# Vision tower on one core: block-diagonal values by DMA instead of block-diagonal probabilities, and another order of issues

**Profiler page.** How to read it: one execution, slowest core, us unless ns; L and a number is a source line. 1 busy time by engine, 2 the same in 40 slices (tenths; PEclk the granted TensorE clock), 3 DMA queues, 4 the chain that set the end, 5 groups by cost and what they waited for, 6 DMA issues and landing times.

```text
span 285.0 us, 6144 instructions
## 1 busy us (share of the span) xinstructions
PE 237.1 (83%) x2276; PEld 219.4 (77%) x2276; DVE 192.1 (67%) x577; ACT 133.5 (47%) x308; POOL 136.4 (48%) x160
## 2 busy tenths in 40 slices
PE   0987979699999999866851299999999999999920
PEld 0876878598989898755740199999999999999920
DVE  4142562557777779896677168798989898989500
ACT  1021535072727574725414065758584848482310
POOL 7010304131727174755434033386868686856264
PEclk9999999799999999995775589999999999999985
DMA  6923185312242524251111664447566483303033
GB/s 204 341 78 90 28 255 184 94 25 73 81 163 77 169 79 163 83 177 40 38 37 65 235 189 149 188 154 220 188 187 220 155 259 118 39 2 41 0 39 39
DMA packets 14758, 35.38 MB, mean 124 GB/s; under 512 B 3397, under 2 KB 7434, under 8 KB 12682
## 3 DMA queue, kind: packets, MB, share of 16 engines
q1 hardware_dynamic: 11402, 30.66, 32.0%
q0 software_dynamic: 3328, 4.34, 8.2%
HBM read 25.00 MB, written 7.90 MB: 115 GB/s over the span
## 4 chain that ended last, share of the span: by engine, by line
PE 62%; SPq 11%; DVE 9%; DMA 7%; issue 4%; ACT 3%; POOL 3%; POOLq 1%; ACTq 0%
PE psum L823 6%; PE psum L992 6%; PE psum L994 6%; PE psum L993 5%; PE psum L1009 5%; PE psum L1010 5%; PE psum L1011 5%; SPq L239 5%; PE psum L857 4%; PE psum L844 4%; PE psum L803 3%; DMA b_sb<-in_b 3%; PE psum L880 3%; PE psum L870 2%; POOL out L394 2%
## 5 line engine op out<-in xcount | busy, mean ns | idle before, releaser
L337 POOL TENSOR_TENSOR w_lo<-w_sb,w_hi 128x512 fp32r<-128x512 f32 x32 | 43.0, 1435 | 32.4 <-ACT w_hi L418 32.4
L394 POOL DMA_INDIRECT out<-yr,back x24 | 38.2, 1590 | 19.0 <-issue 9.7
L528 ACT ACTIVATE psum<-psum,b_sb 128x270 f32<-128x270 f32 x64 | 28.2, 446 | 36.7 <-PE psum L994 35.8
L328 POOL TENSOR_TENSOR rstd<-var,half 128x1 f32<-128x1 f32 x24 | 14.1, 588 | 59.8 <-DVE var L580 31.6
L992 PE MATMUL psum<-x_hi,w_hi 128*128 128x270 f32 x128 | 38.1, 298 | 1.6 <-issue 1.6
L1009 PE MATMUL psum<-hid_hi,w_hi 128*128 128x270 f32 x128 | 37.6, 294 | 0.0
L994 PE MATMUL psum<-x_hi,w_lo 128*128 128x270 f32 x128 | 37.4, 292 | 0.0
L993 PE MATMUL psum<-x_lo,w_hi 128*128 128x270 f32 x128 | 37.4, 292 | 0.0
L1010 PE MATMUL psum<-hid_lo,w_hi 128*128 128x270 f32 x128 | 36.8, 288 | 0.0
L1011 PE MATMUL psum<-hid_hi,w_lo 128*128 128x270 f32 x128 | 36.8, 288 | 0.0
L771 DVE CAST hid_hi<-psum 128x270 fp32r<-128x270 f32 x64 | 27.8, 434 | 10.0 <-ACT psum L528 10.0
(11 more groups left out here) (138 smaller groups left out, 515.8 us busy)
## 6 DMA issues: line engine op xcount, KB each, us to landing
w_sb<-in_w SPq DMA_DIRECT2D x16, 1024.0 KB, 5.3
x_sb<-in_xh SPq DMA_DIRECT2D x8, 384.0 KB, 3.9
xbuf<-empty SPq DMA_DIRECT2D x8, 260.0 KB
xg<-xbuf SPq DMA_DIRECT2D x8, 260.0 KB
kblk<-kT SPq DMA_DIRECT2D x64, 32.0 KB, 2.0
out<-h_sb SPq DMA_DIRECT2D x8, 128.0 KB
wt_sb<-in_wt SPq DMA_DIRECT2D x1, 768.0 KB, 5.8
wk_sb<-in_wk SPq DMA_DIRECT2D x1, 512.0 KB, 7.5
```

What stands on the lines that cost most here:

```text
L337: pool.tensor_tensor(w1_lo[:, e % 2, c], w1_sb[:, e % 2, c], w1_hi[:, e % 2, c], ALU.subtract).then_inc(w1_split, 1)
L394: pool.indirect_dma_start(out=out[:, :], out_offset=bass.IndirectOffsetOnAxis(ap=back[0:n, e % 2, t:t + 1], axis=0), in_=yr[0:n, e % 2, t, ...
L528: act.activation(h, h, ACT.Gelu_apprx_tanh, bias=b1_sb[:, e, j:j + 1]).then_inc(h_done, 1)
```

**Old kernel.**

- time, median of 3 runs: 287.63 us
- the profiled execution's own time: 287.1 us
- its span: 285.0 us
- TensorE matmul busy, share of the span: 237.1 us, 83%
- VectorE: 192.1 us, 67%
- ScalarE: 133.5 us, 47%
- GpSimd: 136.4 us, 48%
- granted TensorE clock, mean: 0.924
- chain that ended last: TensorE / Sync queue / VectorE / DMA: 62% / 11% / 9% / 7%

**Computes.**

```python
# x: 64 images of 3x64x64 -> 16 tokens each (patches of 16x16), N = 1024 tokens, D = 256; all float32
h = patchify(x) @ tok_W.T + tok_b
h = h + attn(layernorm(h))
h = h + moe(layernorm(h))

def attn(x):                      # 16 heads, head size 16; attention is within one image (16 tokens)
    Q1, Q2 = split(x @ Wq); K1, K2 = split(x @ Wk); V = x @ Wv
    lamb = exp(sum(lq1 * lk1)) - exp(sum(lq2 * lk2)) + LAMBDA_INIT
    attn = softmax(Q1 K1' * scaling) - lamb * softmax(Q2 K2' * scaling)
    return layernorm((attn @ V) @ Wo) * gamma + beta

def moe(x):                       # 8 experts, the best 2 of each token, gates renormalised,
    ...                           # at most 269 slots an expert, taken in order of the tokens
    y = gelu(x @ W1[e] + b1[e]) @ W2[e] + b2[e]
```

**Modification.** The mask, the spread probabilities `pw`, and their sixteen transposes and four copies go. Compact probabilities are transposed in two blocks of 128x128, and one ScalarE copy puts them into `pz` (pairs of images, with zeros between). The values of a group go from PSUM to `v_sb`, by one DMA to `vpass` in DRAM, and in the next round by eight DMAs to their own places in the zeroed `vblk`. The weighted values now come out token by token (`o_sb`), and two more transposes bring them back to columns (`oT`). The sum of the two halves of the probabilities moves from GpSimd to VectorE. Of the eight key DMAs the even ones are issued by Sync and the odd ones by ScalarE; the zero-fills are spread over rounds 0, 1, 2 and 3, behind the keys and values of the round. In the order of VectorE and TensorE, the embedding of group t+2 moves ahead of the close of routing.

```diff
@@ -58,6 +57,7 @@
         xbuf = nc.dram_tensor("xbuf", (SLOTS + K * N, ROW), F32, kind="Internal").ap()
+        vpass = nc.dram_tensor("vpass", (2, P, D), F32, kind="Internal").ap()
         wg_sb = sb("wg_sb", [P, DC, E])
...
@@ -128,10 +128,11 @@
         kblk = sbf("kblk", [P, HB, QC, P])
         qz = sbf("qz", [P, QC * PAIRS, 4, S])
-        pf = sbf("pf", [P, HEADS, P])
-        pw = sbf("pw", [P, HEADS, GI, S])
+        pz = sbf("pz", [P, DC * PAIRS, 4, S])
+        vblk = sbf("vblk", [P, 2, GI, HB, DC * HD])
         wo_sb = sbf("wo_sb", [P, DC, D])
-        v_sb = sbf("v_sb", [P, 2, HEADS, 2 * HD])
+        v_sb = sbf("v_sb", [P, D])
+        o_sb = sbf("o_sb", [P, D])
         sd = sbf("sd", [P, NHB, S])
         ex = sbf("ex", [P, NHB, S])
         prob = sbf("prob", [P, HEADS, S])
...
@@ -235,15 +237,33 @@
                 sp.wait_ge(k_ready, g + 1)
                 if g >= 1:
                     sp.wait_ge(s_done, g)
+                for j in range(0, HB, 2):
+                    sp.dma_start(kblk[j * HD:(j + 1) * HD, j, :, :], kT[j * HD:(j + 1) * HD, :, :]).then_inc(kblk_in, 16)
+
+            def values_away(g):
+                sp.wait_ge(v_ready, g + 1)
+                sp.dma_start(vpass[g % 2, :, :], v_sb[:, :]).then_inc(v_out, 16)
+
+            def spread_values(g):
+                r = g % 2
+                if g == 0:
+                    sp.wait_ge(v_blank, 1)
+                sp.wait_ge(v_out, 16 * (g + 1))
+                if g >= 2:
+                    sp.wait_ge(pv_done, g - 1)
+                whole = vpass[r, :, :].rearrange("(i s) (h e) -> h s i e", s=S, h=HB)
                 for j in range(HB):
-                    sp.dma_start(kblk[j * HD:(j + 1) * HD, j, :, :], kT[j * HD:(j + 1) * HD, :, :]).then_inc(kblk_in, 16)
-
-            def blank_slots():
-                sp.wait_ge(made, 16)
-                for e in range(E):
+                    sp.dma_start(vblk[j * S:(j + 1) * S, r, :, j, :], whole[j, :, :, :]).then_inc(vblk_in[r], 16)
+
+            def blank_slots(first, last):
+                if first == 0:
+                    sp.wait_ge(made, 16)
+                for e in range(first, last):
                     whole, rest_ = slots(xbuf, e * CAP)
                     sp.dma_start(whole, empty[:, 0:SP2, :]).then_inc(zeroed, 16)
                     sp.dma_start(rest_, empty[0:ST, SP2, :]).then_inc(zeroed, 16)
+
+            def blank_out():
                 whole, rest_ = slots(out, N)
                 sp.dma_start(whole, empty[:, 0:SP2, 0:D]).then_inc(base_done, 16)
                 sp.dma_start(rest_, empty[0:ST, SP2, 0:D]).then_inc(base_done, 16)
...
@@ -260,14 +280,20 @@
                     sp.dma_start(out[d * P:(d + 1) * P, :], h_sb[:, d, :]).then_inc(base_done, 16)
                 if a < G:
                     spread_keys(a)
+                if 1 <= a <= G:
+                    spread_values(a - 1)
                 if a + 4 < G:
                     sp.dma_start(x_sb[:, a + 4, :, :], xh[:, a + 4, :, :]).then_inc(x_in[a + 4], 16)
-                if t == 1:
-                    blank_slots()
+                if t < 3:
+                    blank_slots(3 * t, min(3 * t + 3, E))
+                if t == 3:
+                    blank_out()
                 if t in (4, 6):
                     sp.dma_start(w1_sb[:, t // 2 - 2, :], w1[t // 2 - 2, :, :]).then_inc(w1_in[t // 2 - 2], 16)
                 if t in (5, 7):
                     sp.dma_start(w2_sb[:, t // 2 - 2, :], w2[t // 2 - 2, :, :]).then_inc(w2_in[t // 2 - 2], 16)
+                if a < G:
+                    values_away(a)
             for r in range(2):
                 sp.wait_ge(sent[r], 16 * K * (G // 2))
...
@@ -286,7 +312,7 @@
         @block.gpsimd
         def _(pool):
-            pool.memset(v_sb[:, :, :, :], 0.0).then_inc(blank, 1)
+            pool.memset(pz[:, :, :, :], 0.0).then_inc(blank, 1)
             pool.memset(qz[:, :, :, :], 0.0).then_inc(blank, 1)
             pool.memset(empty[:, :, :], 0.0).then_inc(made, 1)
             pool.memset(ident[:, :], 0.0).then_inc(made, 1)
...
@@ -337,28 +363,12 @@
                     pool.tensor_tensor(w1_lo[:, e % 2, c], w1_sb[:, e % 2, c], w1_hi[:, e % 2, c],
                                        ALU.subtract).then_inc(w1_split, 1)
-            def spread_probs(b):
-                pool.wait_ge(pn_ready, b + 1)
-                if b >= 1:
-                    pool.wait_ge(pw_act, b)
-                    pool.wait_ge(pw_pool, b)
-                pair = ex[:, :, :].rearrange("p (h b) s -> p h b s", b=2)
-                pool.tensor_tensor(prob[:, :, :], pair[:, :, 0, :], pair[:, :, 1, :], ALU.add).then_inc(p_ready, 1)
-                pool.wait_ge(p_ready, b + 1)
-                if b >= 1:
-                    pool.wait_ge(pt_done, 4 * b)
-                for i in range(WACT, GI):
-                    ins = pool.tensor_scalar(pw[:, :, i, :], prob[:, :, :], same[:, i, 0:1], 1.0, ALU.mult, ALU.mult)
-                ins.then_inc(pw_pool, 1)
-
             def tick(t):
-                a, b, c, d = t, t - 1, t - 2, t - 3
+                a, c, d = t, t - 2, t - 3
                 if d >= 0:
                     power(ln2_var, ln2_rstd, var[:, 1:2], rstd[:, 1:2], d)
                 if d >= 1:
                     send_rows(d - 1)
-                if 0 <= b < G:
-                    spread_probs(b)
                 if 0 <= c < G:
                     power(lno_var, lno_rstd, var[:, 0:1], rstd[:, 0:1], c)
                 if a + 2 < G:
...
@@ -423,6 +433,15 @@
                     act.wait_ge(kblk_in, 16 * HB * g)
                 act.activation(kT[:, :, :], bank[0][:, :], ACT.Copy).then_inc(k_ready, 1)
+            def spread_keys(g):
+                if g == 0:
+                    act.wait_ge(k_blank, 1)
+                act.wait_ge(k_ready, g + 1)
+                if g >= 1:
+                    act.wait_ge(s_done, g)
+                for j in range(1, HB, 2):
+                    act.dma_start(kblk[j * HD:(j + 1) * HD, j, :, :], kT[j * HD:(j + 1) * HD, :, :]).then_inc(kblk_in, 16)
+
             def queries_out(g):
                 act.wait_ge(q_done, g + 1)
                 if g >= 1:
...
@@ -432,61 +451,44 @@
             def values_out(g):
                 act.wait_ge(v_done, g + 1)
-                if g >= 2:
-                    act.wait_ge(pv_done, g - 1)
-                own = v_sb[:, g % 2, :, :].rearrange("p (q b) d -> p q (b d)", b=2)
-                for n in range(2):
-                    ins = act.activation(own[:, :, n * 3 * HD:n * 3 * HD + HD],
-                                         bank[3][:, 0:D].rearrange("p (q b d) -> p q b d", b=2, d=HD)[:, :, n, :], ACT.Copy)
-                ins.then_inc(v_ready, 1)
-
-            def prob_out(c, n):
-                act.wait_ge(pt_done, 4 * c + n + 1)
-                if n == 0 and c >= 1:
+                if g >= 1:
+                    act.wait_ge(v_out, 16 * g)
+                act.activation(v_sb[:, :], bank[3][:, 0:D], ACT.Copy).then_inc(v_ready, 1)
+
+            def probs_out(c):
+                act.wait_ge(pt_done, c + 1)
+                if c >= 1:
                     act.wait_ge(pv_done, c)
-                act.activation(pf[:, 4 * n:4 * n + 4, :], bank[4 + n % 2][:, :], ACT.Copy).then_inc(pf_ready, 1)
-
-            def spread_probs(b, first, last):
-                if first == 0:
-                    act.wait_ge(p_ready, b + 1)
-                    if b >= 1:
-                        act.wait_ge(pt_done, 4 * b)
-                for i in range(first, last):
-                    ins = act.activation(pw[:, :, i, :], prob[:, :, :], ACT.Copy, scale=same[:, i, 0:1])
-                if last == WACT:
-                    ins.then_inc(pw_act, 1)
+                act.activation(pz[:, :, 0:4:3, :], bank[4][:, 0:D].rearrange("p (m i t) -> p m i t", i=2, t=S),
+                               ACT.Copy).then_inc(pz_ready, 1)
             def tick(t):
                 a, b, c, d = t, t - 1, t - 2, t - 3
                 if 0 <= c < G:
-                    prob_out(c, 0)
-                    prob_out(c, 1)
+                    probs_out(c)
                 if 0 <= b < G:
                     act.wait_ge(sd_ready, b + 1)
                     act.activation(ex[:, :, :], sd[:, :, :], ACT.Exp, scale=SCALE).then_inc(ex_ready, 1)
                 if a < G:
                     keys_out(a)
+                    spread_keys(a)
                 if 0 <= c < G:
-                    prob_out(c, 2)
-                    prob_out(c, 3)
+                    act.wait_ge(pv_done, c + 1)
+                    act.activation(o_sb[:, :], bank[5][:, 0:D], ACT.Copy).then_inc(o_ready, 1)
                 if d >= 0:
                     act.wait_ge(x2t_done, d + 1)
                     act.activation(x2T[:, :, :], bank[7][:, 0:D], ACT.Copy).then_inc(x2t_ready, 1)
                 if a < G:
                     queries_out(a)
+                if 0 <= c < G:
+                    act.wait_ge(ot_done, c + 1)
```

(92 more changed lines are left out.)

**Predicted.** The prediction took TensorE to bound the front's middle (14.24 us a round) and the Sync queue its third round. It summed 5 + 1 + 3 less 1 for the middle, about 8 us, to 280 us, between 272 and 287 us.

**After the run.** Slower: a run takes 0.69% more time than it did.

The changed kernel took 289.32 us (median of 14 runs, 287.08 to 291.33), beside 288.01 us for the kernel before (14 runs). The ratio is 1.0069, with a 95% interval of 1.0042 to 1.0096. The profiled execution after took 290.18 us, with a span of 288.4 us.

A forecast was written before the change was run, and what follows sets the result against it.

The forecast's parts named there:

- ScalarE's issues: In each front round, four key-block issues hold ScalarE 2.5 us, ahead of copies that TensorE and then VectorE's routing need.
- the 1.45 us a round that TensorE saves: On TensorE in the front, each round loses sixteen transposes (about 1.9 us) and gains four (about 0.45).
- strongest way to end slower: Front rounds stretch to 16 us and gaps drop TensorE's clock, ending near 293 us; chance of slower 0.10.
- The late value blocks: Value blocks arriving late through DRAM, one of two possible reasons for front rounds stretching to 16 us.
- the middle of the front: Steady rounds of the front, the first half of the span: minus 1 to plus 2 us in all.
- the loop of ScalarE and VectorE: Work of both engines in the front's middle, expected to set each round at 14 to 15 us.
- the likeliest case: The kernel ends faster by over 1%, chance 0.76, with 280 us as the predicted time.
- The step on the sides: Third round's scores start 4 to 6 us earlier through two key queues and spread zero-fills, plus one microsecond from the clock.
- The end of the front: Last, latency-bound part of the front: fewer evictions and transposes give 3 to 4 us less; the second transposition takes 1 back.

**Why the prediction was wrong.**

**The main cause.** The changed kernel is 0.7% slower (289.32 us against 288.01, ratio 1.0069, 1.0042 to 1.0096) because ScalarE issues four of the eight key blocks between the copy of the keys and the copies that TensorE waits for. The four issues take 2.4 to 2.8 us in most rounds, in ScalarE's order; TensorE waits 6.9 us in all for the weighted values' copy in rounds 4 to 7 (1.14, 1.41, 1.66 and 2.67 us), and after all of these gaps but the first it is granted half its clock for some microseconds. That eats what the compact probabilities save. With the same four issues moved behind those copies, and nothing else changed, the kernel took 280.81 us; with two blocks instead of four issued there it took 277.67 us; with all of them back on Sync it took 283.7 us. And the kernel before, given only these four issues, went up by 15.4 us, from 287.69 to 303.08 us.

**What the prediction had right.** It named ScalarE's issues (2.5 us for four) as what would swallow the 1.45 us a round that TensorE saves, and it named, as its strongest way to end slower, that stretched rounds would let the clock fall. It gave that case 293 us and left it out of the sum; the case that came about was that one, in a milder form (rounds of 13.5 to 16.7 us). The late value blocks that it named beside it did not come about.

**The step that failed: the middle of the front, put at minus 1 to plus 2 us.** The sum charged it plus 1; it came to plus 5.75 us from the scores of round 3 to those of round 8 (69.83 us before, 75.58 after). The prediction took the loop of ScalarE and VectorE as 14 to 15 us against 14.24 us before. In its place stood TensorE, waiting behind ScalarE's issues and then running at half clock. Two things were wrong in this term.

- It had one length, 14.24 us, to compare with. The traces show that only the rounds with an embedding last that long: round 6 to 7 took 11.81 us before (97.19 to 109.00), and 13.53 us after (97.16 to 110.69). The stall does not shrink where TensorE has less to do: TensorE waited 1.66 us in that round.
- It charged nothing for the clock in the likeliest case. In the changed kernel the round from 66.67 to 80.94 us had a gap of 1.1 us and kept full clock, 14.27 us; the round from 80.94 to 97.16 us had one of 1.4 us, was granted 0.50 behind it, and took 16.22 us. The rows of the first (timeline of TensorE):

```profile
75.09 0.44 PE L883 MATMUL psum<-ident,o_sb 128*128 128x128 f32 x2 [1.14 <-ACT o_sb L477]
...
76.78 1.03 PE L891 MATMUL psum<-wo_sb,oT 128*128 128x256 f32 x4
```

In the second the same copy came with a gap of 1.41 us (89.63), and the output projection took 1.91 us (91.79). The second round is 1.95 us longer and its gap only 0.27 us: the other 1.7 us are the clock's, which is more than the gap itself. The first shows that the gap alone had already eaten the saving: 14.27 us, as before.

**The step on the sides was sized too high.** The third round's scores were to start 4 to 6 us sooner, with one more microsecond from the clock. They started 2.9 us sooner (49.99 against 52.88). They did run at full clock (1.95 us against 2.81), but TensorE then waited 1.87 us for the weighted values and the clock fell later in the same round, which took that microsecond back. Nearly all of the 2.9 us came from the second queue: with all keys on Sync and the zero-fills still spread, the scores started at 52.68, because six zero-fills and the eight new value blocks stood ahead of the keys there. Keys from two queues were to come 2.5 us sooner; rounds 1 and 2 gained nothing from it (26.23 and 37.39 us against 26.24 and 37.24), because the copy of the queries stood behind the issues and the next embedding waited for it. Timeline of the changed kernel, 18 to 51 us:

```profile
22.51 0.60 ACT L449 ACTIVATE qz<-psum 128x512 f32<-128x512 f32 x1 [2.93 <-issue]
...
23.25 2.83 PE L811 MATMUL psum<-wt_sb,x_sb 128*128 128x256 f32 x12 [1.72 <-ACT qz L449]
```

Before, the keys landed late there and TensorE waited 1.61 us for them; after, it waits 1.72 us for the queries' copy. One wait was exchanged for another of the same size.

**The end of the front was put at 3 to 4 us less, with 1 taken back; it brought 1.3 us.** From the scores of round 8 to the first transpose of the experts' stage, 37.86 us became 36.55 us. The chain there runs through VectorE's routing, whose operations the change leaves alone, and through TensorE at half clock. Before, the weighting of the last values had full clock; after, it had not (granted clock from 140 to 142 us: 1.00 before, 0.50 after).

The last weighting took 1.93 us in the changed kernel and 1.08 us in the kernel before. One group earlier it was the other way round, 1.08 us after and 1.94 before, so this difference does not explain by itself why the end gave so little; that stays open. The sixteen transposes of the old form had filled the wait for the routing and came ahead of a stretch at full clock; whether they were what raised it was not tried.

**What was not the cause.** Without any transfer of the values the kernel took 290.41 us, and with the sum of the probabilities back on GpSimd 290.87 us: neither is faster than the changed kernel. Both still had the four issues on ScalarE, so they show that the sum and the transfers did not cause the loss, and not what they cost without the stall. The transfers do cost something there: with all keys on Sync the last group's value blocks, issued only when the store to DRAM had landed, held its weighting back by about 2.7 us. The compact form as such is a gain: with all key issues on Sync, a round with an embedding and no wait took 12.81 us against 14.23 us before, which is the predicted saving of 1.45 us of matrix work a round.

**What to carry to other kernels.**

A DMA issue is an instruction of the engine that issues it. Moving four issues of 0.6 us to the compute engine with the lowest busy share is free only if nothing that another engine waits for stands behind them, so look for the slack at that very place and not at the busy share: here 1.2 to 1.4 us fitted in three rounds and 2.4 us or more did not, and in two later rounds 1.5 to 2.1 us did not fit either. Where it does not fit, issue fewer there (277.67 us) or move the issues behind the urgent copies (280.81 us) before giving the second queue up (283.7 us). And when TensorE is near its limit, price a gap of it twice: once for the gap, and once for what the granted clock may do behind it. Here that second price was 1.7 us in one round and nothing in another.

**What the runs showed of the hardware that was not expected.**

- Issuing a key block took 0.61 us on ScalarE (median), about as on Sync (0.59), and at times more: four took 2.44 to 2.80 us in six of eight rounds, and 2.95 and 3.68 us in the others; the longest single issue took 1.59 us. A value block of 16 KB took about 0.43 us to issue.
- A gap of 1.4 us in TensorE's work was followed by a granted clock of 0.50 in one round (88 to 90 us busy 0.59 of 2 us, then 0.71 and 0.50); in the round before it, with a gap of 1.1 us (74 to 76 us busy 0.91 of 2 us), the clock stayed at 1.00. The length of the gap alone does not decide it: with two key blocks on ScalarE, a gap of 2.37 us (108 to 112 us busy 1.63 of 4 us) left the clock at 1.00.
- The Trainium skill, "Perfetto Trace Analysis", section "DMA Optimizations", says that balancing DMAs over sync, scalar and GpSimd may help if the bottleneck is the making of descriptors and not the transfer. In these runs it helped or hurt by the dose: none, two and four of eight blocks on ScalarE gave 283.7, 277.67 and 289.32 us.
